# Six units of the first parts in flight in place of five, the sixth unit's buffers in four other slots

**Profiler page.** How to read it: one execution, slowest core, us unless ns; L and a number is a source line. 1 busy time by engine, 2 the same in 40 slices (tenths; PEclk the granted TensorE clock), 3 DMA queues, 4 the chain that set the end, 5 groups by cost and what they waited for, 6 DMA issues and landing times.

```text
span 3226.4 us, 115523 instructions
## 1 busy us (share of the span) xinstructions
PE 2869.6 (89%) x50121; PEld 2277.1 (71%) x50121; DVE 2350.0 (73%) x5926; ACT 1500.8 (47%) x3314; POOL 915.4 (28%) x735
## 2 busy tenths in 40 slices
PE   4888888998888888888899999999999999999996
PEld 3666666666676766666777777777777777777776
DVE  5676777777675767776575677778788787787875
ACT  2434444444443433433545455554555545555453
POOL 2443444443332324442120122212122122222210
PEclk8988888889997988888999999999999999999998
DMA  8007000001232320002233310000000000000000
GB/s 286 6 21 255 12 18 19 11 17 32 75 88 71 86 74 17 15 19 85 80 88 83 87 37 15 10 13 15 8 15 10 13 15 9 15 10 14 15 5 6
DMA packets 176029, 142.96 MB, mean 44 GB/s; under 512 B 24941, under 2 KB 162160, under 8 KB 175528
## 3 DMA queue, kind: packets, MB, share of 16 engines
q1 hardware_dynamic: 150920, 88.51, 9.8%
q10 hardware_dynamic: 20512, 38.67, 3.3%
q0 software_dynamic: 4096, 8.40, 0.9%
HBM read 78.75 MB, written 56.57 MB: 42 GB/s over the span
## 4 chain that ended last, share of the span: by engine, by line
PE 61%; DVE 24%; ACT 6%; issue 4%; SPq 2%; DMA 1%; POOL 0%; DVEq 0%; POOLq 0%
PE ps L1451 7%; PE ps L1296 6%; PE ps L1396 6%; PE ps L1401 3%; PE ps L1442 3%; PE ps L1416 3%; DVE smax L1095 3%; PE ps L1320 3%; PE ps L1258 2%; PE ps L1280 2%; PE ps L1328 2%; PE ps L1378 2%; PE ps L1222 2%; DVE rstd L913 2%; PE ps L1249 2%
## 5 line engine op out<-in xcount | busy, mean ns | idle before, releaser
L692 POOL TENSOR_TENSOR big<-big,xn 128x512 f32<-128x512 f32 x64 | 113.0, 1766 | 629.6 <-DVE xn L1096 629.5
L1451 PE MATMUL ps<-xT,late 128*128 128x256 f32 x1024 | 250.5, 394 | 0.5 <-DVE xn L967 0.3
L673 POOL TENSOR_TENSOR big<-kT,qmask 128x1024 f32<-128x1024 f32 x84 | 159.1, 1894 | 298.1 <-ACT kT L752 223.7
L913 DVE SCALAR_TENSOR_TENSOR rstd<-mv,rstd 128x2 f32<-128x2 f32 x320 | 133.0, 416 | 149.6 <-ACT rstd L735 149.1
L1467 PE MATMUL ps<-late,big 128*128 128x128 f32 x2048 | 239.7, 278 | 0.0
L1467 PEld LDWEIGHTS ps<-late,big 128*128 128x128 f32 x2048 | 233.6, 194 | 4.0 <-issue 0.2
L1296 PEld LDWEIGHTS ps<-vz,big 64*64 64x64 f32 x10752 | 189.1, 149 | 55.0 <-issue 53.4
L687 POOL TENSOR_TENSOR big<-big,dmask 128x512 f32<-128x512 f32 x84 | 87.6, 1043 | 490.8 <-ACT big L771 490.7
L821 ACT ACTIVATE big<-ps,cols 128x256 f32<-128x256 f32 x512 | 201.9, 483 | 36.9 <-PE ps L1451 35.6
L1296 PE MATMUL ps<-vz,big 64*64 64x9 f32 x10752 | 198.0, 209 | 20.9 <-issue 15.6
L776 ACT ACTIVATE big<-ps 128x1024 f32<-128x1024 f32 x168 | 162.4, 1020 | 115.6 <-PE ps L1280 115.6
(11 more groups left out here) (314 smaller groups left out, 7077.9 us busy)
## 6 DMA issues: line engine op xcount, KB each, us to landing
tw<-in_e_w SPq DMA_DIRECT2D x156, 256.0 KB, 3.0
bucket<-tw ACTq DMA_DIRECT2D x2, 18880.0 KB, 59.5
tx<-bucket SPq DMA_DIRECT2D x78, 64.0 KB, 1.8
tb<-in_e_b SPq DMA_DIRECT2D x78, 64.0 KB, 3.4
bucket<-txT SPq DMA_DIRECT2D x78, 64.0 KB, 1.6
xa<-x_kept SPq DMA_DIRECT2D x32, 128.0 KB, 2.4
qT<-in_ctxT SPq DMA_DIRECT2D x32, 128.0 KB, 2.1
out_dram<-xb SPq DMA_DIRECT2D x32, 128.0 KB, 1.9
```

Source lines behind the costliest of these rows:

```text
L913: follow(u, dve.scalar_tensor_tensor(a, mv[u][:, :, 1], LN_EPS[i], y, ALU.add, ALU.mult))
L1451: m = mm(bank(b)[:, UT * (c % 2):UT * (c % 2 + 1)], g_w1[:, e, P * f:P * (f + 1)], xT[u][:], start=True, stop=True)
```

**Old kernel.**

- median of 3 runs: 3236.16 us (3231.08 to 3237.75)
- the profiled execution: its own time, its span: 3228.16 us, 3226.4 us
- PE busy: 2869.6 us, 89%
- PEld (weight loads, beside PE) busy: 2277.1 us, 71%
- DVE busy: 2350.0 us, 73%
- ACT busy: 1500.8 us, 47%
- POOL busy: 915.4 us, 28%
- mean granted clock of PE: 0.931

**Computes.**

```python
x = _layernorm(x + _L0_attn_ref(x, ...))               # first part
x = _layernorm(x + _L0_xattn_ref(x, ctx_1024, ctx_1024, ...))   # first part
x = _layernorm(x + _L0_ffn_ref(x, ...))                # 8 experts, one for each token
x = _layernorm(x + _L1_attn_ref(x, ...))               # second part
x = _layernorm(x + _L1_xattn_ref(x, ctx_1024, ctx_1024, ...))   # second part
x = _layernorm(x + _L1_ffn_ref(x, ...))                # second part, 4 experts, top 2

def _lha_attention(x, Wq, Wk, Wv, Whq, Whk, Wo):       # the core of _L0_attn_ref
    q = einsum('bsd,dhf->bshf', x, Wq)                 # k, v in the same way
    qb = softmax(einsum('bshf,hfn->bshn', q, Whq))     # the buckets; kb from k
    logits = einsum('bqhf,bkhf->bhqk', q, k) / sqrt(DH)
    logits = logits + 0.1 * einsum('bqhn,bkhn->bhqk', qb, kb)
    out = einsum('bhqk,bkhf->bqhf', softmax(logits), v)
    return einsum('bqhf,hfd->bqd', out, Wo)
def _L0_ffn_ref(...):
    idx = argmax(softmax(xt @ Wr + br)); xn = layernorm(xt)
    h = relu(onehot x xn x W1 + b1[idx]); y = (onehot x h x W2 + b2[idx]) * gates
```

**Patch.**

`SLOTS` goes from 5 to 6. The first 24 units use all six slots in their first parts, the last eight use five. The tile with the buckets (`hb`) is transposed in place: `hash_T`, the probabilities and the buckets share one 2 x 1024 area, in blocks for each token tile, so that a first part needs 4352 elements of `big` for each partition in place of 6144, and the fifth slot's small buffers move down in `late`. The elements 4352 to 6143 of `big0` to `big3`, 7 KB, are used by second parts only; all of the sixth slot's buffers but one lie there. `tail_free` makes the copies of the first second parts' v projection wait until the sixth slot's last unit has been saved and scattered. All five order strings and the bank string are new (cut here).

```diff
@@ -18,7 +18,8 @@
 BU = UT // S
 UNITS = B * S // UT
 
-SLOTS = 5
+
+SLOTS = 6
 B_SLOTS = 4
 TSLOTS = 2
 H, DH, QUAD = 16, 8, 4
@@ -119,9 +120,11 @@
 
 
 def jobs():
-    at = (UNITS % SLOTS) % min(B_SLOTS, SLOTS)
-    units = [("a", n, n % SLOTS) for n in range(UNITS)] + [("l", 0, SLOTS - 1)]
-    units += [("b", n, (at + n) % min(B_SLOTS, SLOTS)) for n in range(UNITS)]
+    most, own = (SLOTS - 1, B_SLOTS) if SLOTS > B_SLOTS else (SLOTS, SLOTS)
+    first = UNITS * 3 // 4 // SLOTS * SLOTS
+    units = [("a", n, n % SLOTS if n < first else (n - first) % most) for n in range(UNITS)] + [("l", 0, most - 1)]
+    units += [("b", n, (UNITS - first + n) % most % own if SLOTS <= B_SLOTS else (UNITS - first + n) % own)
+              for n in range(UNITS)]
     turn = [0] * SLOTS
     for kind, n, slot in units:
         yield Job(kind, n, slot, turn[slot])
@@ -132,98 +135,98 @@
 
 
 ORDER = dict(
-    pe=("00010021122112200011000101201102312014300103312311401002243101120310012410204120221301203144033121223123030020"
...
+    pe=("00010011110001101010234502102102121301300303224455431421131424520120011202503002303023202310203141140321224134"
...
 )
 
-BANKS = ("0012462124506402442244046024020404567460205471475474607540764604045604645402340456540242420201314302014240234"
...
+BANKS = ("0012462415330465040012346064464023243230346024015001412020450423301240454044604011202401023404560103431120240"
...
 WIDTH = dict(scores=4, scoresT=4, w_scores=4, hash=2, hashT=2, pv=2, out=2, t_hidden=2, w_ctx=2, g_out=3, shift=0)
 
 
@@ -370,48 +373,63 @@
         def slots(name, shape, dt=F32):
             return [sb(f"{name}{u}", shape, dt) for u in range(SLOTS)]
 
-        def big_slots(name, shape, at):
-            own = [sb(f"{name}{u}", shape)[:] for u in range(SLOTS - 1)]
+        own_slots = min(B_SLOTS, SLOTS)
+
+        def shaped(a, shape):
+            if len(shape) == 2:
+                return a
+            dims = "abc"[:len(shape) - 1]
+            return a.rearrange(f"p ({' '.join(dims)}) -> p {' '.join(dims)}", **dict(zip(dims, shape[1:])))
+
+
+        big = [sb(f"big{u}", [P, 6144])[:] for u in range(own_slots)]
+
+        def big_slots(name, shape, fifth, sixth):
             size = 1
             for k in shape[1:]:
                 size *= k
-            last_one = late[:, at:at + size]
-            if len(shape) > 2:
-                dims = "abc"[:len(shape) - 1]
-                last_one = last_one.rearrange(f"p ({' '.join(dims)}) -> p {' '.join(dims)}", **dict(zip(dims, shape[1:])))
-            return own + [last_one]
-
-        xa, xb, xn = (big_slots(n, [P, TU, D], 6144 + 256 * k) for k, n in enumerate(("xa", "xb", "xn")))
+            own = [sb(f"{name}{u}", shape)[:] for u in range(own_slots)]
+            if SLOTS > own_slots:
+                tail, at = sixth
+                own += [shaped(late[:, fifth:fifth + size], shape), shaped(big[tail][:, at:at + size], shape)]
+            return own
+
+        xa, xb, xn = (big_slots(n, [P, TU, D], 4352 + 256 * k, (0, 5376 + 256 * k)) for k, n in enumerate(("xa", "xb", "xn")))
         attn, yg = xn, xn
-        xT, qT, kT = (big_slots(n, [P, UT], 6912 + 256 * k) for k, n in enumerate(("xT", "qT", "kT")))
+        xT, qT, kT = (big_slots(n, [P, UT], 5120 + 256 * k, (1, 5376 + 256 * k)) for k, n in enumerate(("xT", "qT", "kT")))
         aT = xT
-        vz = big_slots("vz", [P, TU, H, DH + 1], 7680)
-        smax = big_slots("smax", [P, P], 7968)
-        rden = big_slots("rden", [P, TU * H], 8096)
-        stats, mv = slots("stats", [P, TU, 6]), slots("mv", [P, TU, 2])
-        lnlog, rstd = slots("lnlog", [P, TU]), slots("rstd", [P, TU, 4])
+        vz = big_slots("vz", [P, TU, H, DH + 1], 5888, (2, 5376))
+        smax = big_slots("smax", [P, P], 6176, (2, 5664))
+        rden = big_slots("rden", [P, TU * H], 6304, (2, 5792))
+        stats, mv = big_slots("stats", [P, TU, 6], 6336, (3, 5376)), big_slots("mv", [P, TU, 2], 6348, (3, 5388))
+        lnlog, rstd = big_slots("lnlog", [P, TU], 6352, (3, 5392)), big_slots("rstd", [P, TU, 4], 6354, (3, 5394))
         hbm, hbr = ([x[:, :, 2 * H * k:2 * H * (k + 1)] for x in xn] for k in range(2))
         hbs = hbm
         wmax, wrec = [x[:].rearrange("p (t q) -> p t q", t=TU) for x in smax], [x[:, :, 0:S] for x in xn]
-        lg, lgm = slots("lg", [P, TU, E0]), slots("lgm", [P, TU, 8])
-        le, oh, oh2 = (slots(n, [P, TU, E0]) for n in ("le", "oh", "oh2"))
+        lg, lgm, le, oh, oh2 = (big_slots(n, [P, TU, E0], 6368 + 16 * k, (3, 5408 + 16 * k))
+                                for k, n in enumerate(("lg", "lgm", "le", "oh", "oh2")))
         chosen = slots("chosen", [P, TU, E0], BF16)
         gateT = [x[0:E0, :] for x in qT]
-
-        big = big_slots("big", [P, 6144], 0)
-
         def part(a, b, pattern, **k):
             return [t[:, a:b].rearrange(pattern, **k) for t in big]
 
-        kexp = part(0, 1024, "p (i t) -> p i t", i=QUAD)
-        qexp = part(1024, 2048, "p (i t) -> p i t", i=QUAD)
-        probs = part(2048, 4096, "p (t f) -> p t f", t=TU)
-        hash_T = [part(2048 + 1024 * n, 3072 + 1024 * n, "p (i t) -> p i t", i=QUAD) for n in range(2)]
-        hb = part(4096, 6144, "p (t f) -> p t f", t=TU)
-        spread = part(4096, 4608, "p (i t) -> p i t", i=QUAD)
-        mT = [t[:, 4608:4736] for t in big]
-        ctxT = dict(a=[t[:, 4736:4992] for t in big], b=[t[:] for t in qT])
-        hT = part(2048, 3072, "p (c t) -> p c t", c=FC)
+        extra = SLOTS > own_slots
+        of_first = [big[u][:, 0:4352] for u in range(own_slots)] + [late[:, 0:4352]] * extra
+        kexp_at = [t[:, 0:1024] for t in of_first] + [big[k][:, 4352:5376] for k in range(0, extra)]
+        qexp_at = [t[:, 1024:2048] for t in of_first] + [big[1 * k + 1][:, 4352:5376] for k in range(0, extra)]
+        kexp, qexp = ([t.rearrange("p (i t) -> p i t", i=QUAD) for t in x] for x in (kexp_at, qexp_at))
+
+        hb = [[t[:, 2048 + 1024 * k:3072 + 1024 * k] for k in range(TU)] for t in of_first]
+        if extra:
+            hb.append([big[2 + k][:, 4352:5376] for k in range(TU)])
+        hash_T = [[[x[:, 512 * n:512 * (n + 1)].rearrange("p (i t) -> p i t", i=QUAD) for x in tiles] for tiles in hb]
+                  for n in range(2)]
+        probs = hb
+
+        spread = [t[:, 0:512].rearrange("p (i t) -> p i t", i=QUAD) for t in kexp_at]
+        mT = [t[:, 512:640] for t in kexp_at]
+        ctxT = dict(a=[t[:, 4096:4352] for t in of_first] + [big[2][:, 5824:6080] for _ in range(extra)], b=qT)
+        hT = [t.rearrange("p (c t) -> p c t", c=FC) for t in kexp_at]
         wqT = part(0, 2048, "p (c t) -> p c t", c=NCH)
         wkT = part(2048, 4096, "p (c t) -> p c t", c=NCH)
         wvt = part(4096, 6144, "p (t f) -> p t f", t=TU)
@@ -475,6 +493,14 @@
         taking = [x for x in STEPS_OF["pe"] if x[0] != "shift"]
         assert len(BANKS) == len(taking), (len(BANKS), len(taking))
         BANK = {x: int(b) for x, b in zip(taking, BANKS)}
+
+        def tail_free(eng, at, i):
+
+            if SLOTS > own_slots and i < 2 and at.n < own_slots:
+                sixth = max((j for j in JOB.values() if j.slot == SLOTS - 1), key=lambda j: j.turn)
+                at.wait_ge("placed", 0, None, sixth)
+                eng.wait_ge(sem["saved", SLOTS - 1], 16 * (sixth.turn + 1))
+                eng.wait_ge(sem["scattered", SLOTS - 1], 16 * TU * (sixth.turn + 1))
 
         block = ctx.enter_context(nc.Block())
 
@@ -678,7 +704,7 @@
                 if s == "b_scale":
 
                     at.wait_ge("hb_rec")
-                    e = hb[u][:, i, 0:512].rearrange("p (h n) -> p h n", n=NBK)
+                    e = hb[u][i][:, 0:512].rearrange("p (h n) -> p h n", n=NBK)
                     done(pool.tensor_tensor(e, e, hbr[u][:, i, 0:H].unsqueeze(2).broadcast_to((P, H, NBK)),
                                             ALU.mult), "hb_norm")
                 if s == "maxT":
@@ -753,7 +779,7 @@
                         done(activate(qT[u][:], here[:, 0:UT], ACT.Identity, scale=1.0 / SQ8, bias=col(bq)), "qT")
                 if s == "hash":
                     at.wait_ge("hb_diff")
-                    e = hb[u][:, i, :]
+                    e = hb[u][i]
                     activate(e[:, 0:512], e[:, 0:512], ACT.Exp, scale=SQ8)
                     done(activate(e[:, 512:1024], e[:, 512:1024], ACT.Exp), "hb_exp")
                 if s == "projv":
@@ -762,9 +788,9 @@
                                   here[:, 0:UT].rearrange("p (x d) -> p x d", d=DH), ACT.Copy), "vz")
                 if s == "hashT":
                     at.wait_ge("hbT_ps")
-                    done(activate(hash_T[0][u][:, :, P * i:P * (i + 1)], here.rearrange("p (i q) -> p i q", i=QUAD),
+                    done(activate(hash_T[0][u][i], here.rearrange("p (i q) -> p i q", i=QUAD),
                                   ACT.Copy, scale=0.1), "qbT")
-                    done(activate(hash_T[1][u][:, :, P * i:P * (i + 1)],
```

(65 more changed lines are left out.)

84 lines of the change are left out of this document (47 added, 37 removed).

**Forecast.** The prediction took PE to bound the kernel, with only its idle time from about 100 to 1200 us on the path: 3236 - 35 (idle) - 6 (clock) + 4 (new wait), or about 3200 us, range 3155 to 3240 us.

**After the run.** The edit cost 2.5% of the run time.

The changed kernel took 3318.82 us (median; 3310.41 to 3321.06) beside 3236.91 us for the kernel before: 82 us slower, a ratio of 1.0252 with a 95% interval of 1.0230 to 1.0274. The span of the profiled execution went from 3226.4 to 3315.5 us.

What follows compares the result with a forecast made beforehand.

Steps and rivals of the forecast that it cites:

- PE bounds the kernel, and in the first parts it is not kept full.: First parts, 400 to 1200 us: PE busy 702.04 of 800 us, 98 us or 12.2% idle; second parts 5.8% idle.
- No other engine is near full there: DVE has 582 us: First parts, 400 to 1200 us: DVE, busy 582 of 800 us, and the other engines besides PE have room.
- adds no work on any engine: Whole change: no instruction removed and no work added; the first 24 units' chains get one more unit to hide behind.
- The idle share goes half way to that of the second parts: First parts, about 100 to 1200 us: PE's idle share falls from 12.2% to 9%, 3.2% of 1100 us, saving 35 us.
- Fewer gaps should lift the clock a little.: First parts: clock from 0.88 to 0.90, on perhaps a third of some 950 us of busy time, saving 6 us.
- The last eight units and the second parts go as before.: Last eight of 32 units and second parts: no change expected; only the first 24 units gain a unit to hide behind.
- The wait on the four tails, priced at 4 us.: Before the second parts' value projections on the four tails: a new wait, costing 4 us.
- PE waits in order for units that are not ready: First parts, rival: six units share eight PSUM banks and one order; idle 16%, 3278 us; slower by over 0.2%: 0.18.
- The strongest way to the other side: The rival of PE waiting in order for unready units: 3.8% of 1100 us more, 3278 us; slower by over 0.2%: 0.18.

**Why the prediction was wrong.**

The change was forecast to gain 36 us (3200 us, range 3155 to 3240) and lost 82 us (3318.82 us, ratio 1.0252, interval 1.0230 to 1.0274). The main cause that runs could isolate is this: the new fixed order puts DVE's norm operations of one unit beside GpSimd's masked copies of another, DVE is held until GpSimd is through, and PE, which works its steps off in order, waits for DVE. PE's waits that DVE ended went from 134 to 182 us over the whole span. With the order of the second parts put back as it was before the change, six slots took 3305.21 us beside 3228.18 us for the kernel before, a loss of 77 us. With the two masked copies of each attention of the first parts moved from GpSimd to ScalarE in addition, they took 3261.13 us: 44 of the 77 us came back. Five slots with the same move took 3291.30 us, so six slots were then 30 us faster than five. No run explains the other 33 us of the loss; by the matmul work done, six slots lose from 1200 to 1600 us, where they give way to five.

- **"PE bounds the kernel, and in the first parts it is not kept full."** Right: PE was 88% busy there, and its largest waits were for a layer norm's result. Once DVE was no longer held, six slots took 38.4 us for a unit, where five slots took 41.8 us before the change, or 44.1 us with the same edit.
- **"No other engine is near full there: DVE has 582 us" of 800, and the change "adds no work on any engine".** This is the step that failed. DVE's busy time holds the time for which its operations are held, and that depends on what GpSimd does at that moment. From 400 to 1200 us DVE went from 582 to 633 us with 37 fewer instructions; from 200 to 800 us its held time (what its operations took beyond the lower quartile of their line and shape, where that is over 150 ns) went from 40 to 132 us. The norm's 128x128 operation on one buffer took 2105 ns on average from 300 to 800 us, where it took 369 ns before. Once in each unit, 13 times over all buffers, it was held for over 5 us beside the same GpSimd instructions, which makes up 66 of the 132 us. The Trainium skill says, in "SBUF — State Buffer", section "Who interferes with whom", that a `tensor_scalar` in a mode with two ports and a GpSimd operation exclude each other for the whole instruction, and that ScalarE never takes part. The traces agree that DVE and GpSimd exclude each other: two such operations took 0.60 us alone and 5.79 us while three GpSimd operations of 1.05, 1.89 and 1.89 us ran, and with ScalarE making the copies none took over 0.72 us from 200 to 800 us. The hold lasted not for one GpSimd instruction but for all three in a row.
- **"The idle share goes half way to that of the second parts", 12.2% to 9%.** It went up, from 12.2% to 15.3% (677.47 of 800 us busy). One more unit in flight did not shorten PE's waits here, since the engine that ended most of them was the one being held.
- **"Fewer gaps should lift the clock a little."** The clock from 400 to 1200 us did go from 0.88 to 0.90, the size that was forecast, but without fewer gaps, so the number came true by luck and not by its reason. The 6 us put on it should be 7 by the forecast's own terms, and no run shows the third of PE's busy time that was taken to follow the clock. From 1200 to 1600 us the clock fell from 0.88 to 0.83.
- **"The last eight units and the second parts go as before."** Not so at the joint. From 1200 to 1600 us, where the first parts run out, the changed kernel fell 40 us further behind, counted by the matmul work done (every matmul at the median duration of its shape in the kernel before). This count depends on which work is done first, but with the order of the second parts put back the 44 us lost there stayed lost to the end. With the masked copies on ScalarE six slots fell behind by as much (51 us), so held DVE is hardly the reason; of these, 24 us were lost by five slots with the same move too. It may be the work in flight that has to be finished with fewer units to hide behind, with PE 12.6 us less busy and at a clock of 0.83 for 0.88; no run isolates this, and it stays open. So even with DVE held less, six slots gave back there what they had gained before (29 us ahead of the kernel before at 1200 us, 22 us behind at 1600 us).
- **Second parts.** They are ordered anew as well, with 50 more table loads on ScalarE (64 us). With the old orders from the end of the first parts on, 77 us of the 82 were left, a difference within the noise of the two comparisons. With Gelu exchanged for Relu in both kernels, and so no such loads, the changed kernel was still 107 us slower than the kernel before with the same edit.
- **The wait on the four tails, priced at 4 us.** No run isolates it. The sixth slot's last unit was scattered at 1255 us, and the first gather of a second part came at 1455 us, so the wait was over long before. Transposing in place and the new places are free: alone they ran at 0.9995 (0.9969 to 1.0021) of the kernel before.
- **"PE waits in order for units that are not ready", 3278 us.** The strongest way to the other side had the right sign, and its price came from an idle share of 16%, near the 15.3% that came. Even so it was 41 us short. It named shared PSUM banks and order, not DVE held by GpSimd, and it stopped at 1200 us, where by matmul work only 22 of the 87 us had been lost.

How far the proof goes: moving the copies also loads ScalarE and makes k and q ready at another time, and with five slots the move cost 63 us, as PE's waits for ScalarE went from 63 to 169 us. With six slots PE's waits for DVE fell by 76 us and those for ScalarE rose by 73 us, and PE's busy time fell by 23 us at a mean clock of 0.933 for 0.925. The 44 us are therefore what is left after a price, and the held time's own share can't be read off more closely. Whether another order of the same six slots would have avoided the collision was not run.

**What to carry to other kernels.**

Before more work is put in flight, ask which engine ends the waits that are to be hidden, and whether its busy time is its own: compare the mean duration of each form with its minimum, and look in the timeline at what GpSimd does while a DVE operation is long. With fixed orders a new order is a change of its own; a collision that a steady order repeats in each unit is paid in each unit. When two orders are joined to tell their shares apart, the states at the joint must match, and the distance by work done is to be trusted only where both kernels have done the same work.

**What the hardware showed.**

- A 128x128 `tensor_scalar` of 344 ns took up to 5.54 us: it was held over three GpSimd operations in a row (1.05, 1.89 and 1.89 us), and did not come in between them. It had started 0.71 us before the first of the three, while GpSimd issued a scatter (0.96 us). Beside such an issue alone, operations of the same line took at most 0.54 us in the changed kernel.
- Small operations are held too: the routing's 128x16 `tensor_tensor` with both inputs in SBUF takes 174 ns at the least, and had a median of 1474 ns from 300 to 1500 us in the changed kernel, 176 ns before. In all 13 cases from 313 to 832 us a masked copy of 1.89 us had begun 0.45 us earlier on GpSimd, and the operation ended within 0.04 us behind it. Reductions from SBUF were never longer beside GpSimd (1210 ns in the changed kernel, 1209 ns before).
- Masks on ScalarE took much of the held time away with five slots too (186 to 105 us in all), and the kernel still became 63 us slower: PE's waits for DVE fell by 45 us, and those for ScalarE rose by 106 us.

The routing's operation (least, median and most ns, first and last start in us), in the kernel before and then in the kernel after:

```profile
L995 DVE TENSOR_TENSOR lg<-oh,lgm x27: 174/176/1777, 315.2 to 1478.5; 128x16 f32<-128x16 f32 x27
```

```profile
L1022 DVE TENSOR_TENSOR lg<-oh,lgm x17: 174/1474/1478, 313.8 to 1438.3; 128x16 f32<-128x16 f32 x17
```
